# Attention row maxima: high halves only, two heads in the row halves of TensorE's array, one PSUM place per head with two key pieces, ScalarE copy and VectorE scan

## What was changed

A max piece now covers one expert and 832 keys (c counts blocks of QKEYS) instead of one expert and 416. It takes two places of the ring, one per head; in each place the two banks hold two key halves of 416. The matmuls use only the high part of the queries, with 64 rows each: head 0 in rows 0 to 63 (from q_hi1), head 1 in rows 64 to 127 (from the new q_top, a further ScalarE copy). There are 80 pieces of four matmuls in place of 160 of two. For a piece below the diagonal ScalarE copies the first key half to SBUF (part), and VectorE runs a tensor_tensor_scan with max and max over the second half in PSUM and the copy, carrying its result from piece to piece. For a diagonal piece VectorE does one masked tensor_tensor_reduce over 832 elements per head in place of two over 416. The order of experts is reversed and outermost, and at most one piece of this kind is asked for at a time where a unit's maxima are finished.

```diff
-PIECES = [(u, e, c) for u in range(NU) for c in range(2 * (UNITS[u][1] + 1)) for e in range(NE)]
-PIECES_UPTO = [sum(2 * (UNITS[v][1] + 1) * NE for v in range(u)) for u in range(NU + 1)]
+PIECES = [(u, e, c) for u in range(NU) for e in reversed(range(NE)) for c in range(UNITS[u][1] + 1)]
+PIECES_UPTO = [sum((UNITS[v][1] + 1) * NE for v in range(u)) for u in range(NU + 1)]
+COPIED = {i: n for n, i in enumerate(i for i, (u, e, c) in enumerate(PIECES) if c < UNITS[u][1])}
...
             if piece >= PIECES_UPTO[min(last_unit + 1, NU)] or not ready(piece):
+                return
+            v = PIECES[piece][0]
+            if v and piece + 1 == PIECES_UPTO[v + 1] and ("row", v - 1) not in out:
                 return
...
-            maxima(2, u + 1)
+            maxima(1, u + 1)
...
-SLOT_USERS = [x for x in WORK if x[0] in ("max", "score")]
+SLOT_USERS = [y for x in WORK for y in ([("max", 2 * x[1]), ("max", 2 * x[1] + 1)] if x[0] == "max" else [x] if x[0] == "score" else [])]
...
+        q_top = m.sb("at_q_top", [P, UB, COLS], F32R)
...
-        mx = m.sb("at_mx", [P, UB, 2, NE, 2 * NQB])
+        run = m.sb("at_run", [P, 2, MAXW + 2 * NE])
...
+        part = m.sb("at_part", [P, 2, MAXW])
...
                 def row_max(i):
                     u, e, c = PIECES[i]
                     hp = UNITS[u][0]
-                    pe.wait_ge(x_read, TURN_OF["queries", u, 1] + 1)
+                    pe.wait_ge(x_half, HALF_OF["queries", u, 1])
...
-                    slot = take_slot(pe, ("max", i))
-                    for l in range(2):
-                        ins = pe.matmul(psR[0:QB, slot, l, 0:MAXW], q_hilo[:, u % UB, l, e * QB:(e + 1) * QB],
-                                        k_hi2[:, l, c * MAXW:(c + 1) * MAXW], start=True, stop=True)
-                    ins.then_inc(p1_full, 1)
+                    slots = [take_slot(pe, ("max", 2 * i + l)) for l in range(2)]
+                    q_of = [q_hi1[0:D, u % UB, 0, e * QB:(e + 1) * QB], q_top[D:P, u % UB, e * QB:(e + 1) * QB]]
+                    for half in range(2):
+                        k0 = c * QKEYS + half * MAXW
+                        for l in range(2):
+                            ins = pe.matmul(psR[0:QB, slots[l], half, 0:MAXW], q_of[l], k_hi2[lanes[l], l, k0:k0 + MAXW],
+                                            start=True, stop=True)
+                            if half:
+                                ins.then_inc(p1_full, 1)
...
+                    if l:
+                        act.activation(q_top[D:P, u % UB, :], psX[D:P, 0:COLS], ACT.Copy, scale=SCALE)
...
+                def row_max(i):
+                    u, e, c = PIECES[i]
+                    if c == UNITS[u][1]:
+                        return
+                    for j in (2 * i, 2 * i + 1):
+                        act.wait_ge(p1_full, j + 1)
+                        if j >= 2:
+                            act.wait_ge(p1_read, j - 1)
+                        act.activation(part[0:QB, j % 2, :], psR[0:QB, SLOT_OF["max", j] % SLOTS, 0, 0:MAXW],
+                                       ACT.Copy).then_inc(half_there, 1)
...
-                    got = psR[0:QB, SLOT_OF["max", i] % SLOTS, :, 0:MAXW]
-                    dve.wait_ge(p1_full, i + 1)
-                    if c < 2 * b:
-                        dve.tensor_reduce(mx[0:QB, u % UB, :, e, c:c + 1].rearrange("p l o -> p (l o)"), got, AX.X,
-                                          ALU.max).then_inc(p1_read, 1)
-                        return
-                    mask = hide_row[0:QB, (c - 2 * b) * MAXW:(c - 2 * b + 1) * MAXW]
-                    if i >= 2:
-                        dve.wait_ge(p1_read, i - 1)
                     for l in range(2):
-                        ins = dve.tensor_tensor_reduce(scrap[0:QB, i % 2, l, :], got[:, l, :], mask, 1.0, -3.0e38, ALU.add, ALU.max,
-                                                       mx[0:QB, u % UB, l, e, c:c + 1])
-                    ins.then_inc(p1_read, 1)
+                        j = 2 * i + l
+                        got = psR[0:QB, SLOT_OF["max", j] % SLOTS, :, 0:MAXW]
+                        dve.wait_ge(p1_full, j + 1)
+                        if j >= 2:
+                            dve.wait_ge(p1_read, j - 1)
+                        if u and i == PIECES_UPTO[u]:
+                            dve.wait_ge(m_ready, u)
+                        if c < b:
+                            dve.wait_ge(half_there, 2 * COPIED[i] + l + 1)
+                            dve.tensor_tensor_scan(run[0:QB, l, e:e + MAXW], got[:, 1, :], part[0:QB, l, :],
+                                                   run[0:QB, l, e + MAXW - 1:e + MAXW] if c else NEG, ALU.max, ALU.max
+                                                   ).then_inc(p1_read, 1)
+                        else:
+                            dve.tensor_tensor_reduce(scrap[0:QB, l, :, :], got, hide_row[0:QB, :].rearrange(
+                                "p (h k) -> p h k", h=2), 1.0, NEG, ALU.add, ALU.max,
+                                run[0:QB, l, MAXW + NE - 1 + e:MAXW + NE + e]).then_inc(p1_read, 1)
...
-                                                mx[0:QB, u % UB, l, :, 0:seen], AX.X, ALU.max, negate=True)
+                                                run[0:QB, l, first:MAXW + 2 * NE - 1].rearrange("p (x e) -> p e x", e=NE), AX.X, ALU.max, negate=True)
```

More of the change, by code:

```diff
@@ L2165, in key_chunks @@
 def key_chunks(c):
-    return range(c * MAXW // KCH, ((c + 1) * MAXW - 1) // KCH + 1)
+    return range(c * QKEYS // KCH, ((c + 1) * QKEYS - 1) // KCH + 1)
 def order_of_work():
@@ L2295, in stage_attention @@
         hide_b = m.sb("at_hide_b", [P, NE, TURN_OWN], BF16)
-        scrap = m.sb("at_scrap", [P, 2, 2, MAXW])
+        scrap = free[:, (PTS + 2) * 2 * COLS:(PTS + 4) * 2 * COLS].rearrange("p (l h c) -> p l h c", l=2, h=2)
         summed = m.sb("at_summed", [P, P])
-        mx = m.sb("at_mx", [P, UB, 2, NE, 2 * NQB])
+        run = m.sb("at_run", [P, 2, MAXW + 2 * NE])
         negm = m.sb("at_negm", [P, NE, D + 1])
@@ L2315, in stage_attention @@
         p1_full, p1_read = m.sem("at_p1_full"), m.sem("at_p1_read")
-        m_ready = m.sem("at_m_ready")
+        m_ready, half_there = m.sem("at_m_ready"), m.sem("at_half_there")
+        part = m.sb("at_part", [P, 2, MAXW])
         s_full, e_ready, pv_done = m.sem("at_s_full"), m.sem("at_e_ready"), m.sem("at_pv_done")
@@ L2499, in _ @@
                         act.activation(onx[0:QB, hp, par, NE, 0:2 * NE], gb_sb[0:QB, hp, :], ACT.Copy).then_inc(biases, 1)
-                mine = {"keys": keys, "queries": queries, "row": row, "turn": turn, "score": score, "weigh": weigh}
+                mine = {"keys": keys, "queries": queries, "row": row, "turn": turn, "score": score, "max": row_max, "weigh": weigh}
                 for what, *x in WORK:
@@ L2524, in row_max @@
                     b = UNITS[u][1]
-                    got = psR[0:QB, SLOT_OF["max", i] % SLOTS, :, 0:MAXW]
-                    dve.wait_ge(p1_full, i + 1)
-                    if c < 2 * b:
-                        dve.tensor_reduce(mx[0:QB, u % UB, :, e, c:c + 1].rearrange("p l o -> p (l o)"), got, AX.X,
-                                          ALU.max).then_inc(p1_read, 1)
-                        return
-                    mask = hide_row[0:QB, (c - 2 * b) * MAXW:(c - 2 * b + 1) * MAXW]
-                    if i >= 2:
-                        dve.wait_ge(p1_read, i - 1)
-                    for l in range(2):
-                        ins = dve.tensor_tensor_reduce(scrap[0:QB, i % 2, l, :], got[:, l, :], mask, 1.0, -3.0e38, ALU.add, ALU.max,
-                                                       mx[0:QB, u % UB, l, e, c:c + 1])
-                    ins.then_inc(p1_read, 1)
+                    for l in range(2):
+                        j = 2 * i + l
[14 more added lines that the diff above has]
+                                run[0:QB, l, MAXW + NE - 1 + e:MAXW + NE + e]).then_inc(p1_read, 1)
                 def maxima(u):
-                    seen = 2 * (UNITS[u][1] + 1)
-                    dve.wait_ge(p1_read, PIECES_UPTO[u + 1])
+                    first = MAXW - 1 if UNITS[u][1] else MAXW + NE - 1
+                    dve.wait_ge(p1_read, 2 * PIECES_UPTO[u + 1])
                     if u:
```

## What the kernel has to compute

```python
sx = jnp.einsum('bsh,ndh->bnsd', x, hl_w) + hl_b[None, :, None, :]
q = jnp.einsum('bnsd,neod->bneso', sx, wq)
k = jnp.einsum('bnsd,nod->bnso', sx, wk)
v = jnp.einsum('bnsd,nod->bnso', sx, wv)
causal = jnp.where(jnp.tril(jnp.ones((s, s), bool)), 0.0, -jnp.inf).astype(x.dtype)
scores = jnp.einsum('bnesd,bntd->bnest', q, k) * d ** 0.5 + causal
att = jax.nn.softmax(scores, axis=-1)
qkv = jnp.einsum('bnest,bntd->bnesd', att, v)
```

## The kernel as it stood

| what | value |
|---|---|
| median of 3 runs | 1405.07 us (1405.05 to 1422.17) |
| profiled execution | 1416.67 us; span of its slowest core 1414.8 us |
| spans of the 8 cores | 1393.9 to 1414.8 us |
| granted TensorE clock by core | 0.909 to 0.929 |
| busy share of the span, slowest core | PE 89%, PEld 64%, DVE 71%, ACT 46%, POOL 22% |
| max-piece matmuls (L2407) | x320, first at 996.9 us, last at 1314.3 us |
| scores' exponentials (L2489) | x132, 1013.6 to 1364.5 us |

### Profiler output for the unedited kernel

One profiled execution on the slowest core, in us unless ns is written; L12 is line 12 of the kernel. 1 busy time (PEld: TensorE's weight loads), 2 busy tenths in 40 slices (PEclk: granted clock), 3 DMA queues, 4 the chain that ended last, 5 costly groups with the idle time before them and its releaser, 6 DMA issues. The chain is left out here.

```text
span 1414.8 us, 18607 instructions; the slowest of 8 cores (1393.9 to 1414.8 us)
## 1 busy us (share of the span) xinstructions
PE 1254.6 (89%) x6599; PEld 911.1 (64%) x6599; DVE 1006.5 (71%) x2012; ACT 649.1 (46%) x1059; POOL 317.8 (22%) x308
## 2 busy tenths in 40 slices
PE   3599999997899888887999999898799999989963
PEld 1266666676566568757999999865555554655533
DVE  3686787877577634648999999456579867788733
ACT  3364555554322232337877877445223344422432
POOL 0000000000000033344322222100124556335542
PEclk9789999998888857997999999999689999999985
DMA  9999999813100000008999999210000000000000
GB/s 295 306 320 332 338 343 336 295 53 89 61 0 1 0 1 1 20 1 144 211 183 170 171 170 183 40 47 1 10 1 1 1 1 0 1 1 1 1 1 12
DMA packets 38555, 146.54 MB, mean 104 GB/s; under 512 B 7481, under 2 KB 14680, under 8 KB 32833
## 3 DMA queue, kind: packets, MB, share of 16 engines
q1 hardware_dynamic: 25361, 101.06, 21.8%
q0 software_dynamic: 13104, 44.31, 17.0%
HBM read 144.93 MB, written 0.43 MB: 103 GB/s over the span
## 5 line engine op out<-in xcount | busy, mean ns | idle before, releaser
L1543 PE MATMUL ga_acc<-h_hi,ga_e_lo 128*128 128x258 f32 (+1 forms) x676 | 194.5, 288 | 7.4 <-DVE ga_e_lo L1474 5.8
L2340 POOL TENSOR_TENSOR X<-X 128x624 f32<-128x624 f32 (+12 forms) x124 | 161.3, 1301 | 168.7 <-ACT X L2489 167.8
L1545 PE MATMUL ga_acc<-h_hi,ga_e_hi 128*128 128x258 f32 (+1 forms) x676 | 192.6, 285 | 0.0
L1544 PE MATMUL ga_acc<-h_lo,ga_e_hi 128*128 128x258 f32 (+1 forms) x676 | 192.3, 284 | 0.0
L407 PE MATMUL gc_acc<-gc_cols,gc_xs 128*128 128x512 f32 x312 | 145.3, 618 | 25.6 <-DVE gc_xs L502 25.6
L2489 ACT ACTIVATE X<-at_psR 128x832 f32<-128x832 f32 (+6 forms) x132 | 97.5, 738 | 143.9 <-PE at_psR L2431 71.0
L1543 PEld LDWEIGHTS ga_acc<-h_hi,ga_e_lo 128*128 128x128 f32 (+1 forms) x676 | 129.0, 191 | 9.8 <-DVE ga_e_lo L1474 6.7
L1544 PEld LDWEIGHTS ga_acc<-h_lo,ga_e_hi 128*128 128x128 f32 (+1 forms) x676 | 129.2, 191 | 0.0
L1545 PEld LDWEIGHTS ga_acc<-h_hi,ga_e_hi 128*128 128x128 f32 (+1 forms) x676 | 128.8, 191 | 0.0
L407 PEld LDWEIGHTS gc_acc<-gc_cols,gc_xs 128*128 128x128 f32 x312 | 61.1, 198 | 96.4 <-issue 95.2
L1463 DVE SCALAR_TENSOR_TENSOR ga_ring<-ga_ab,f 128x512 f32<-128x512 f32 (+1 forms) x182 | 120.6, 705 | 3.2 <-ACT ga_ab L1406 3.2
(11 more groups left out here) (365 smaller groups left out, 2448.9 us busy)
## 6 DMA issues: line engine op xcount, KB each, us to landing
gc_rows<-in_adj SPq DMA_DIRECT2D x26, 1664.0 KB, 16.7
ga_ring<-in_adj_blocks POOLq DMA_DIRECT2D x78, 512.0 KB, 7.9
gc_cols<-in_adjT SPq DMA_DIRECT2D x26, 768.0 KB, 12.3
gc_raw<-in_adj_late SPq DMA_DIRECT2D x18, 1024.0 KB, 14.8
gc_raw<-in_adj_late SPq DMA_DIRECT2D x9, 512.0 KB, 13.5
ga_ring<-in_adj_tail POOLq DMA_DIRECT2D x13, 256.0 KB, 5.8
hy_win<-in_in_wT SPq DMA_DIRECT2D x1, 2336.0 KB
X<-in_x SPq DMA_DIRECT2D x1, 1408.0 KB
```

What stands on the lines that cost most here:

```text
L1543: pe.matmul(to, lo, h_hi[0:r, 2 * k + j, :], start=(k + j == 0), stop=False)
L1544: pe.matmul(to, hi, h_lo[0:r, 2 * k + j, :], start=False, stop=False)
L1545: ins = pe.matmul(to, hi, h_hi[0:r, 2 * k + j, :], start=False, stop=last)
L2340: eng.tensor_tensor(to, to, got, ALU.add).then_inc(done, 1)
```

## A guess before measuring

TensorE was taken to set the pace in the attention. With a slow scan, 35 us saved less 31 and 10 lost plus 15 filled gave 9 (30 with a fast one); leaning slow, it predicted 1394 us, range 1374 to 1414.

## On the chip

Slower: a run takes 4.0% more time than it did.

The changed kernel takes 1470.45 us (median; 1467.18 to 1475.44) where the kernel before, run beside it, took 1413.62 us (1405.05 to 1422.2). The ratio is 1.040, with a 95% interval of 1.029 to 1.051. The kernel before took 1405.1 us in two of its four executions and 1422.2 us in the other two, which is why the interval is wide. In some executions the cores of one half of the chip run at a lower clock whatever the kernel, and ratios here leave those out. The prediction was 1394 us.

What follows compares the result with a forecast made beforehand.

Steps and rivals of the forecast that it cites:

- TensorE sets the pace, and a pair in two row halves runs together: Attention: TensorE busy 208.7 of 220 us; two matmuls in different row halves and banks were expected to run together.
- A new piece saves 0.44 us, so 80 pieces save 35 us: Max matmuls on TensorE: a new piece of four costs about 0.5 us where two old ones cost 0.94.
- the forecast's sum (9 us saved): Whole kernel with a slow scan: 35 saved, less 31 and 10 lost, plus 15 filled, gives 9 us saved.
- The scan takes twice the time per element: VectorE's scans: at twice the old reduction's time per element (832 in 1020 ns), the slow case the forecast leaned to.
- The loop is then 2.9 us: From one max piece to the next: matmuls, ScalarE copy and two slow scans take about 2.9 us against a 2.2 step.
- the loss of 45 steps: Steps with slow scans: some 45 wait on the loop and lose 0.7 us each, 31 us.
- The loop costs 31 us below the diagonal and 10 on it: TensorE's waits for VectorE: some 45 steps lose 0.7 us each, 24 steps with diagonal pieces 0.4 each.
- Projections and other work fill 15 us of the waits: TensorE's waits in the attention: projections of keys and queries fill part of them, perhaps 15 us.
- The strongest way to the other side, 1421 us,: Slow scans and copies delaying exponentials: TensorE waits 0.9 us in 68 steps, 61 us against 35 saved and 10 filled.

## Afterwards

### Why the prediction was wrong

The forecast was 1394 us, 11 us faster than before. Measured were 1470 us, slower by 4.0% (2.9 to 5.1%).

**The main cause.** From one max piece (the matmuls for one block of row maxima) to the next there is now a loop of 3.68 us on the path of TensorE, against steps of 2.2 us (a step is a score, the max pieces beside it and a product with the values): matmuls of both heads into two of the three PSUM places, ScalarE's copy behind the exponential, two scans of 1.0 us, and only then the next piece. TensorE waited 56.4 us for these places where it had waited 16.0. With the max matmuls on all 128 rows again, so with this loop alone, the kernel took 1468.6 us, as long as the whole change: 62 us lost. In the profile of that kernel's slowest core TensorE was idle 35.1 us more than before and busy 27.8 us more, at a clock of 0.88 where it had 0.95. **The second cause** is that the gain meant to pay for the loop never came. Matmuls on 64 rows, two heads at once, save TensorE 16 us at full clock (80 x 0.20 us, an estimate), but the granted clock of the stage, from the first max matmul to the last exponential, fell from 0.95 to 0.84. With the row halves alone on the old kernel it took 1439.2 us against 1406.4.

Step by step:

- *TensorE sets the pace, and a pair in two row halves runs together.* Right: the two start 10 ns apart. This agrees with the Trainium skill, "TensorE: Matmul & The Clock Gate", "Part 3: Packing small matmuls — row/col tiling", which says that small matmuls given different places in the array run concurrently.
- *A new piece saves 0.44 us, so 80 pieces save 35 us.* This step failed, and it is the larger part of the miss: TensorE's busy time in the stage rose by 9.7 us instead of falling by 35. That is 45 of the 59 us between the forecast's sum (9 us saved) and the stage (50 us longer). It failed twice. First the size: an old piece was priced at 0.47 us, from its start to the next instruction's. But a step of the old kernel grows only from 0.47 to 0.85 us when a piece is put in it, and to 1.23 with two, so two old pieces cost 0.76 us. A new one costs 0.56, and 80 save 16 us. Then the clock: the step took the trace's for given, and in the stage it fell from 0.95 to 0.84. From 16 us saved to 9.7 us more busy, the lower clock cost about 26 us (an estimate from these two).
- *Why the clock fell.* With both heads in the same row half and nothing else changed, the kernel took about 4.3% longer; TensorE was busy for 40.00 of 40 us at a clock of 0.60 in a window where the kernel before had 1.00. Its clock fell behind each of three waits of 1.35 to 1.54 us and then stayed low for 27 to 51 us, while of three such waits in the kernel before, 1.46 to 1.90 us, one was followed by a fall, of 4 us. So the fall comes behind a wait, and with 64 rows it came more often and lasted much longer. With all 128 rows and half the columns, which should save 30 us at full clock (160 x 0.19, an estimate), the kernel took 1419.0 us: the clock was 0.86 to 0.90 from 1000 to 1360 us, was 0.96, and waits grew by 10 us. So shorter matmuls bring a lower clock too. With the loop alone, 128 rows and full columns, it was 0.87 to 0.92.
- *The scan takes twice the time per element.* Right: 1.01 to 1.07 us for 416 elements, where the reduction took 1.02 for 832. The Trainium skill, "DVE: opcode table, instruction layouts, handler registers and perf-mode slots", section "6. Datapath and trigger behaviour", says that the built-in scan runs at half throughput; the trace agrees.
- *The loop is then 2.9 us.* Mis-sized: 3.68 us. Its own terms, 0.5 for the matmuls, 0.5 for a copy and two scans of 1.02, add up to 3.0, which would have made the loss of 45 steps 36 us and not 31. The engine times were nearly right (0.56 of matmuls, 0.46 of a copy, 2.06 of scans make 3.1); left out is the hand-over between engines and ScalarE's order: 0.83 us from the matmuls' start to the copy, which comes behind an exponential, and 0.65 from the copy's start to the scan's. With a reduction straight from PSUM, as long as the scan, the kernel was about 30 us faster (1439.3 us): the copy cost that by standing in the chain.
- *The loop costs 31 us below the diagonal and 10 on it.* The waits grew by 30.9 us behind pieces below the diagonal (40.3, was 9.4) and by 9.5 behind the masked ones on it (16.1, was 6.6). The first agreement is luck: 34 waits of 1.2 us stand where 45 of 0.7 were forecast, and the loop was longer than the one they were worked out from.
- *Projections and other work fill 15 us of the waits.* This failed too. The measured waits are what is left after any filling, and they are 40 us more than before, where the forecast had 41 less 15.
- *The strongest way to the other side, 1421 us,* named this loop and the copy behind the exponential, but again with 35 us saved at full clock, and so came 49 us short.

The two causes don't add. Undoing the row halves in the changed kernel gave 1468.6 us against 1470.5, undoing copy and scan 1439.3, the row halves alone cost 33 us. A TensorE that already waits loses less to a low clock, and one that runs slowly waits less; the record fits this, but no run tests it apart. The loop's cost splits in part: with 128 rows and plain reductions, so with two places held through two reads of 1.0 us, the waits were 40.1 us, the time 1446.8 us and the stage 34 to 46 us longer than before, against 56 to 63 us with copy and scan. With copy and scan cut to a quarter of the columns the stage of six cores was within 4 us of before, which points to the time for which the two places are held. The new order of the pieces was in all these kernels and never alone.

### What to carry to other kernels

Before a forecast counts time saved on TensorE at the clock of the trace, it should ask what the shorter or emptier matmuls do to the granted clock; a run that only shortens them, with everything else left alone, settles it for little. What a matmul costs is read from steps with and without it (here 0.38 us), not from its start to the next one's (0.47). A piece that takes two of three places at once makes the next one wait for the whole chain of readers: follow that chain with its hand-overs, engine by engine, and not the sum of busy times. A copy that frees no time on the engine it is meant to relieve (here VectorE, 281.8 us against 278.4) only adds a link.

### What the runs showed of the hardware that was not expected

- With the max matmuls on 64 rows, both heads in one row half, TensorE's granted clock stayed at its lower level without a gap: 0.50 in a window of 40 us with TensorE busy 39.93 us, 0.60 in one with 40.00, where the 128-row form of the same kernel had 0.83 and 1.00.
- In that kernel each of three waits of TensorE of 1.35 to 1.54 us was followed by a fall of the clock from 1.00 to 0.50, for 27 to 51 us; in the 128-row form one of three waits of 1.46 to 1.90 us was, for 4 us.
- Four 64-row matmuls, two and two in different row halves and started 10 ns apart, took 0.56 us. A single pair between 128-row matmuls saved almost nothing: a step with it took 0.84 us, with a 128-row pair 0.85. With both heads in one row half the step took 1.02 us.
- The clock with pairs in both row halves was 0.81 to 0.91 from 1000 to 1360 us by core, better than with both heads in one half one after the other (0.74 to 0.81).
- The cores of one execution, with the same program, differed by 26 us together with the clock: 0.907 and 1411.8 us beside 0.881 and 1437.8 us.
